# Decoder layer on one core: the end of the self-attention mixed with the expert weights and the start of the cross-attention, separate row scales for the second tile of rows, and the last weight column subtracted by GpSimd in the second turn

**Profile.** The page is one execution under the profiler, slowest core; times in us unless marked ns, Lnnn a source line. Parts: engine busy times, 40 slices in busy tenths (PEclk is TensorE's granted clock), DMA queues, the critical chain, the costliest instruction groups (busy, mean ns, idle before and its releaser), DMA issues.

```text
span 810.4 us, 20150 instructions
## 1 busy us (share of the span) xinstructions
PE 628.6 (78%) x6598; PEld 545.0 (67%) x6598; DVE 569.7 (70%) x1673; ACT 489.6 (60%) x994; POOL 492.3 (61%) x668
## 2 busy tenths in 40 slices
PE   1459889898873767999999999898598997877600
PEld 0148778777773645888888888787487886766500
DVE  3768888889882556677987977875477664777564
ACT  3746887788832426677777777576354553455514
POOL 5347778777752165463687778673467764666653
PEclk9669999999987958999999999999899998999955
DMA  6602112121111063344311010020132326221141
GB/s 182 170 4 27 22 23 23 23 23 19 23 21 20 0 243 143 152 179 165 127 33 33 17 37 20 19 61 23 42 89 86 101 86 175 64 80 56 56 114 52
DMA packets 115063, 57.40 MB, mean 71 GB/s; under 512 B 70945, under 2 KB 105441, under 8 KB 114977
## 3 DMA queue, kind: packets, MB, share of 16 engines
q1 hardware_dynamic: 105488, 26.49, 14.6%
q10 hardware_dynamic: 4496, 19.02, 6.0%
q0 software_dynamic: 4992, 10.76, 3.9%
HBM read 22.29 MB, written 33.96 MB: 69 GB/s over the span
## 4 chain that ended last, share of the span: by engine, by line
PE 33%; DVE 15%; ACT 6%; issue 6%; POOL 2%; DMA 1%; SPq 1%; ACTq 0%; DVEq 0%; POOLq 0%
PE PS L1114 11%; PE PS L1030 4%; PE PS L1040 3%; DVE W_raw L1967 3%; DVE bn L1670 2%; PE PS L1197 2%; PE PS L1180 2%; PE PS L1199 1%; PE PS L1198 1%; PE PS L1182 1%; PE PS L1181 1%; DVE W_raw L1962 1%; ACT W_raw L1408 1%; ACT W_raw L1485 1%; PE PS L1083 1%
## 5 line engine op out<-in xcount | busy, mean ns | idle before, releaser
L954 PE MATMUL PS<-prod,ident 128*128 128x144 f32 x1024 | 137.5, 294 | 16.9 <-DVE hctx L1702 16.5
L954 PEld LDWEIGHTS PS<-prod,ident 128*128 128x128 f32 x1024 | 131.5, 195 | 25.8 <-issue 21.9
L736 POOL TENSOR_TENSOR prod<-prod,v 128x2048 f32<-128x2048 f32 x32 | 117.5, 3672 | 25.5 <-ACT prod L1287 25.5
L1114 PE MATMUL PS<-W_raw 128*72 128x128 f32 x1024 | 125.6, 276 | 2.9 <-DVE att L1909 1.6
L834 POOL DMA_INDIRECT ys<-W_raw,ids x92 | 91.0, 989 | 59.2 <-ACT W_raw L1469 25.2
L1114 PEld LDWEIGHTS PS<-W_raw 128*72 128x72 f32 x1024 | 112.0, 144 | 8.3 <-issue 4.7
L1888 DVE TENSOR_REDUCE m<-PS 128x8 f32<-128x1024 f32 x64 | 77.9, 1217 | 45.5 <-PE PS L1040 45.5
L1967 DVE SCALAR_TENSOR_TENSOR W_raw<-PS,W_raw 128x512 f16<-128x512 f32 x92 | 60.5, 687 | 52.2 <-ACT W_raw L1459 50.7
L788 POOL DMA_INDIRECT xs<-Y,spot_u x64 | 63.7, 995 | 24.1 <-issue 17.3
L1720 DVE TENSOR_REDUCE PS<-pair_sq 128x128 f32<-128x1024 f32 x64 | 75.1, 1218 | 0.7 <-ACT pair_sq L1306 0.5
L1199 PE MATMUL PS<-W_lo,W_raw 128*128 x368 | 71.8, 224 | 0.0
(11 more groups left out here) (291 smaller groups left out, 1568.4 us busy)
## 6 DMA issues: line engine op xcount, KB each, us to landing
xs<-pad ACTq DMA_DIRECT2D x16, 1152.0 KB, 4.9
Y<-xs SPq DMA_DIRECT2D x46, 144.0 KB, 2.3
W_raw<-ys SPq DMA_DIRECT2D x16, 256.0 KB, 5.2
W_raw<-in_L_ffn_W_dram SPq DMA_DIRECT2D x1, 2048.0 KB
shuffle<-hctx SPq DMA_DIRECT2D x32, 64.0 KB, 3.0
Y<-shuffle SPq DMA_DIRECT2D x32, 64.0 KB, 1.8
cs<-in_ctx_dram SPq DMA_DIRECT2D x8, 256.0 KB, 4.1
out_dram<-W_raw SPq DMA_DIRECT2D x8, 256.0 KB, 2.3
```

What stands on the lines that cost most here:

```text
L736: pool.tensor_tensor(rows[:, :, 0:D].rearrange("p t (d h) -> p t d h", d=HD), a.broadcast_to((P, H, HD, H)), v.broadcast_to((P, H, HD, H)) ...
L954: last = pe.matmul(PS[:, 6, 0:TC], ident[:], prod2[:, i % 2, TC * t:TC * (t + 1)], start=(t == 0), stop=(t == H - 1))
L1114: last = pe.matmul(PS[0:HO, 7, a * P:(a + 1) * P], v_frame[:, i % 2, a, HO * n:HO * (n + 1)], PT[:, i % 2, 8 * a + n, :], start=(n == 0), ...
```

**Old kernel.**

| | before |
|---|---|
| median of 3 runs | 817.18 us (816.96 to 817.2) |
| the profiled execution's own time | 812.16 us |
| its span in the profile | 810.4 us |
| granted PE clock, mean | 0.917 of full speed |
| PE busy | 628.6 us (78%) |
| DVE busy | 569.7 us (70%) |
| ACT busy | 489.6 us (60%) |
| POOL busy | 492.3 us (61%) |

**Reference program.**

```python
# self-attention: bitlinear projections, then attention over the HEADS of one row
xq = act_quant(rmsnorm(x)); wq_ = weight_quant(w)            # per row: 127 / max|x|; ternary weights
scores = einsum('bshd,bstd->bsht', q, k) / Dh ** 0.5
ctx = einsum('bsht,bstd->bshd', softmax(scores), v)
ctx = swapaxes(ctx, 1, 2).reshape(B, S, D)                    # mixes rows and heads
x = layernorm(x + bitlinear(ctx, wo))
# cross-attention over the 128 rows of ctx_1024, 16 heads, with a mask
x = layernorm(x + xattn(ctx_1024, ctx_1024, x, mask, Wq, bq, Wk, bk, Wv, bv))
# mixture of experts
logits = einsum('bsd,ed->bse', tgt, Wr) + br
top_v, top_i = top_k(logits, 2); top_w = softmax(top_v)
h = relu(einsum('bsd,efd->bsef', tgt, W1) + b1)
o = einsum('bsef,edf->bsed', h, W2) + b2
x = layernorm(x + layer_norm(tgt + sum_e(o * router_w)))
```

**Modification.** The turns are cut into single slots, so that the last slots of part A, the eight experts' weights and the first six slots of part B can be put in any order on each engine. (1) The tail: they are interleaved, as listed below. (2) The row scales: tile 1 has its own squares, power and scales, and tiles 2 to 7 follow in pieces over turns 0 and 1; the small loads come behind x. (3) The largest weights are measured by DVE in turn 1 and no longer in turn 8; the maximum over the partitions is made with a PE transpose, a DVE reduction and a PE product and no longer with GpSimd's all-reduce. (4) W1's last column is subtracted in place by GpSimd in turn 1, in four pieces, and PE only transposes.

```diff
@@ PE @@
-                    pe.matmul(PS[:, banks[0], n * P:(n + 1) * P], W1_raw[:, c, :], ident[:], start=True, stop=False)
-                    pe.matmul(PS[:, banks[0], n * P:(n + 1) * P], w_last[:, c:c + 1].broadcast_to((P, P)), minus_ident[:],
-                              start=False, stop=True)
+                    pe.transpose(PS[:, banks[0], n * P:(n + 1) * P], W1_raw[:, c, :], ident[:])
...
-            turns(pe, 2, a_turn)
-            after(pe, z1_ready, T)
-            after(pe, s1_ready, B)
-            after(pe, hctx_ready, B)
-            pe.wait_ge(w_split, E)
...
-            unrolled_turns(2, b_turn)
+            pe.wait_ge(w_abs_ready, 1)
+            after(pe, pair_ready, 2 * B)
+            pe.transpose(PS[0:2, 4, 0:P], w_top_abs[:], ident[:]).then_inc(w_top_turned, 1)
+            one_slot(a_slot, T, 0)
+            expert(0)
+            pe.wait_ge(w_top_ready, 1)
+            pe.matmul(PS[:, 4, 0:2], ones[0:2, :], w_top_diag[:], start=True, stop=True).then_inc(w_top_spread, 1)
+            expert(1)
+            one_slot(a_slot, T, 1)
+            expert(2)
+            expert(3)
+            turn_y(T - 2)
+            one_slot(b_slot, 0, 0)
+            one_slot(a_slot, T, 2)
+            expert(4)
+            expert(5)
+            one_slot(a_slot, T, 3)
+            one_slot(b_slot, 0, 1)
+            expert(6)
+            expert(7)
+            one_slot(b_slot, 0, 2)
+            one_slot(b_slot, 0, 3)
+            turn_y(T - 1)
+            one_slot(b_slot, 1, 0)
+            one_slot(a_slot, T + 1, 2)
+            one_slot(b_slot, 1, 1)
+            cross_turns(b_slot, 1, 2)
@@ POOL @@
+            def center_weights(n):
+                pool.wait_ge(w1_measured, 1)
+                c = slice(E * FC // 4 * n, E * FC // 4 * (n + 1))
+                pool.tensor_tensor(W1_raw[:, c, :], W1_raw[:, c, :], bc(w_last[:, c], D), ALU.subtract).then_inc(w1_centred, 1)
...
+                if isinstance(u, int) and u == 1 and j > 0:
+                    center_weights(j - 1)
+                    if j == 3:
+                        center_weights(3)
...
-                    if isinstance(u, int) and u == T and j == 3:
-                        pool.wait_ge(w_abs_ready, 1)
-                        pool.partition_all_reduce(w_top_abs[:], w_top_abs[:], P, bass.bass_isa.ReduceOp.max
-                                                  ).then_inc(w_top_ready, 1)
@@ ACT @@
+            act.wait_ge(x1_in, 16)
+            x_squares(TB, 2 * TB)
...
-                        x_squares(TB, B)
+                    x_squares(2 * TB * j, 2 * TB * (j + 1))
@@ DVE @@
+                if first:
+                    if j == 1:
+                        dve.wait_ge(x_rms, 2)
+                        x_scales(TB, 2 * TB)
+                        largest_x(2 * TB, 5 * TB)
+                    if j == 2:
+                        largest_x(5 * TB, B)
+                    if j == 3:
                         center_router()
...
+                if isinstance(u, int) and u == 1:
+                    if j == 0:
...
+                        place_biases()
+                        largest_weights(0)
-                    if isinstance(u, int) and u == T and j == 1:
-                        largest_weights(0)
-                    if isinstance(u, int) and u == T and j == 1:
+                    if j == 1:
+                        dve.wait_ge(x_rms, 3)
+                        x_scales(2 * TB, B)
                         largest_weights(1)
-                    if isinstance(u, int) and u == T and j == 2:
+                    if j == 2:
                         largest_weights(2)
-                    if isinstance(u, int) and u == T and j == 3:
-                        weight_scales()
...
+            one_slot(a_slot, T, 0)
+            join_largest()
+            weight_scales()
+            low_weights(0)
+            low_weights(1)
+            one_slot(a_slot, T, 1)
+            low_weights(2)
+            low_weights(3)
+            one_slot(b_slot, 0, 0)
+            one_slot(a_slot, T, 2)
+            one_slot(a_slot, T, 3)
+            low_weights(4)
+            low_weights(5)
+            one_slot(b_slot, 0, 1)
...
+            spread_biases()
+            cross_turns(b_slot, 1, 2)
```

More of the change, by code:

```diff
@@ L432, in tile, with one_slot, cross_turns, turns @@
             return bass.ds(TB * t, TB)
[L434 to L439, removed]
+        def one_slot(slot, u, j):
+            slot(u, u % 2, lambda l: 0 <= u - l < T, j)
+        def cross_turns(slot, u, j):
+            for n in range(TB * u + j, TB * (T + 2)):
+                one_slot(slot, n // TB, n % TB)
+        def turns(eng, lag, slot, chain=None, steps=0):
             for u in range(lag):
-                body(u, u % 2, lambda l, u=u: 0 <= u - l < T)
+                for j in range(TB):
+                    one_slot(slot, u, j)
             with eng.Fori(0, (T - lag) // 2) as pair:
@@ L449, in turns @@
                 for v in range(2):
-                    body(2 * pair + (lag + v), (lag + v) % 2, lambda l: True)
+                    for j in range(TB):
+                        slot(2 * pair + (lag + v), (lag + v) % 2, lambda l: True, j)
             if chain:
@@ L544, in _, with a_slot @@
             bcast_dma(sp, bet[:], beta, xw_in)
[L547 to L565, removed]
+            def a_slot(u, parity, there, j):
+                l, i = divmod(j - 4, TB)
+                l = -l
+                if there(l):
+                    b = TB * (u - l) + i
+                    after(sp, hctx_ready, b + 1)
+                    sp.dma_start(shuffle[batch(u - l, i)].rearrange("a h s d -> s (a h) d"),
+                                 hctx[:, i % 2, :].rearrange("p (h d) -> p h d", h=H)).then_inc(shuffled, 16)
+                    after_dma(sp, shuffled, b + 1)
+                    sp.dma_start(Y[:, batch(u - l, i), :],
+                                 shuffle[batch(u - l, i)].rearrange("a h (q r) d -> (h q) a (r d)", r=D // HD)
+                                 ).then_inc(y_in, 16)
+            turns(sp, 2, a_slot)
+            sp.dma_start(cs[:], ctx_1024[0:TB].rearrange("b s d -> s b d")).then_inc(ctx_in, 16)
+            for j in range(TB):
+                one_slot(a_slot, T, j)
+            with sp.Fori(1, T) as t:
                 after(sp, cT_psum, t)
@@ L762, in invert_roots @@
+            turns(pool, 2, a_slot, ch, A_POOL_STEPS)
             def invert_roots(u):
@@ L827, in _ @@
-            unrolled_turns(2, b_turn)
+                if route_turn(u - 1):
+                    if j == 0:
+                        number_rows(u - 4)
+                    for a in range(2):
+                        post_rows(u - 4, j, a)
+                k = TB * u + j - 1
+                if j == 3 and there(2) and not (isinstance(u, int) and u == T + 1):
+                    invert_roots(u)
+                l, i = divmod(j - 1, TB)
+                if there(-l):
+                    after(pool, split_ready, k)
+                    after(pool, high_ready, k + 1)
+                    for side in range(2):
+                        ch(pool.tensor_tensor(heads(qk_rest[:, side]), heads(qk_f[:, i % 2, side]),
+                                              slots(i, side, 4, 5)[:, :, 0, :], ALU.subtract))
+                    ch.settle()
+                    pool.tensor_tensor(QK[:, i, 1, :, 6 * HD], ones[:, 0:H],
+                                       mask_neg[:, batch(u + l, i)].broadcast_to((P, H)), ALU.mult)
+                    for side, (first, end, by) in enumerate(((1, 4, 2), (0, 2, 1))):
+                        for s in range(first, end, by):
+                            ch(pool.tensor_scalar(slots(i, side, s, s + 1)[:, :, 0, :],
+                                                  heads(qk_rest[:, side]), 1.0, None, ALU.mult))
+                    ch.settle()
+                    for side, low in enumerate((5, 2)):
+                        last = pool.tensor_tensor(slots(i, side, low, low + 1)[:, :, 0, :], heads(qk_rest[:, side]),
+                                                  slots(i, side, 1, 2)[:, :, 0, :], ALU.subtract)
+                        if side == 0:
+                            ch(last)
+                    last.then_inc(split_ready, 1)
@@ L982, in _, with turn_y @@
-            turn_x(0)
-            turns(pe, 2, a_turn)
-            after(pe, z1_ready, T)
-            after(pe, s1_ready, B)
-            after(pe, hctx_ready, B)
-            pe.wait_ge(w_split, E)
+            def turn_y(t):
+                after(pe, yq_ready, t + 1)
+                after(pe, xqT_ready, min(t + 3, T + 1) if isinstance(t, int) else t + 3)
+                for i in range(TB):
+                    last = pe.transpose(PS[:, 7, i * 64:i * 64 + 64].bitcast(BF16), yq[:, i, :], ident16[:])
+                last.then_inc(yqT_psum, 1)
@@ L991, in turn_tile @@
+            turn_x(0)
+            turns(pe, 2, a_slot)
             def turn_tile(t):
@@ L1154, in _ @@
-            unrolled_turns(2, b_turn)
```

(188 more changed lines are left out.)

897 lines of the change are left out of this document (373 added, 524 removed).

**After the run.** Run time went down by 2.9%.

| | before | after |
|---|---|---|
| median | 816.96 us (811.18 to 818.96, 10 runs) | 790.97 us (789.11 to 795.41, 9 runs) |
| ratio to before | | 0.9708, 95% interval 0.9677 to 0.974 |
| the profiled execution's own time | 812.16 us | 793.5 us |
| its span in the profile | 810.4 us | 791.8 us |
| granted PE clock, mean | 0.917 | 0.915 |

The change makes the kernel faster by 2.9%. Executions of one kernel scatter by 6 to 8 us, in two groups: before, three took 811.2 to 811.9 us and seven 816.8 to 819.0; after, six took 789.1 to 791.7 us and three 793.8 to 795.4. The traced execution of before (812.16 us) belongs to the shorter group and that of after (793.5 us) to the longer one. So the two traces differ by 18.6 us and the medians by 26, and no trace shows where the other 7.4 us are.

A forecast was written before the change was run, and what follows sets the result against it. TensorE was taken to bound part A's steady turns and part B from 320 us, no engine between 243 and about 320 us. Tail 28 + 4 - 6 = 26, start 1: 817.2 - 26 - 1 = 790 us, range 777 to 804.

The forecast's parts named there:

- Where the change acts: Between the last self-attention product (243 us) and full part B (about 320 us): no engine full, weights wait for last tile's quantisation.
- that term: Tail: part B's fill runs under the weights and the drain; about 28 of 77 us go, including TensorE's idle 13.43 us.
- The 28 and the 6: Tail: 28 us gained by mixed order, minus-identity products included; 6 us given back by in-order queues and extra part A slots.
- The maxima out of turn 8: Tail: weight maxima leave turn 8, 9 us of VectorE, of which perhaps 4 us were on the path.
- The start: Start of part A: tile 1 about 7 us sooner, 6 us back in turn 1, about 1 us less.
- The first term: Start: with scales of its own, tile 1 comes about 7 us sooner, no longer behind a 4.84 us power of 28 columns.
- the second: Turn 1: 9 us of maxima, half held by VectorE's slack, beside 7.3 us of GpSimd subtractions; 6 us back.

**Why the prediction was right.**

The forecast was 790 us (777 to 804) and the kernel takes 790.97 us. The main cause is the end of the self-attention. From GpSimd's product of batch 28 to the start of part B's ninth VectorE reduction over scores, where part B's slots are full, the traced execution takes 95.2 us where it took 115.6: 20.3 us less, more than the 18.6 between the two spans, since the experts' stage gives 1.6 back. The mixed order makes half of it or more. With the tail put back in its old order and all else left changed, the kernel took 804.3 us, 13.4 more, and the ninth reduction came 10.4 us later.

- Where the change acts was right. It was said that no engine is full between 243 and 320 us, because the weights wait for the last tile's chain and part B for both. TensorE is now full from about 300 us. With only part B's first slots put back behind part A the kernel took 802.5 us and the ninth reduction came 7.5 us later, so the larger part of the order's gain is part B's filling under the drain. The 2.9 us left to the early weights are not clear of the scatter.
- The size of that term was too large. The order and the missing products (those that subtracted W1's last column on TensorE) were to take 28 us away, and waits of one engine's list on another were to give 6 back, 22 us in all. With both the old order and the column's products on TensorE put back, the kernel took 808.0 us, 17.1 more, and the ninth reduction came 16.7 us later, 6.3 of them by the products. The 28 and the 6 were not measured apart. One such wait is in the trace: the last tile's row scales stand behind part B's split in GpSimd's list, ScalarE waits 3.38 us for them (at most 2.2 of it by the split), and TensorE's wait for the rounded rows fell from 13.43 to 6.99 us and did not go. TensorE also ran at half its clock from 285 to 295 us still (0.50).
- TensorE's clock blurs these sizes. In the changed kernel's trace the last 64 self-attention products took 12.46 us; in a kernel with the same instructions there they took 9.82 us, in four others 9.7 to 10.0 and in one 12.7. An estimate from these numbers: at the same clock the order is worth about 13 us and not 10.4, and the products about 6 us beside the mixed tail as in the old one. The medians, 13.4 us for the order, say the same.
- The maxima out of turn 8 were to bring 4 us. With the old order and the products both put back, 4.3 us are left by the traces and 8.7 by the medians, for the maxima, for the missing all-reduce and for the start together. These were not parted, so the 4 us are neither shown nor refuted.
- The start: tile 1 was to come 7 us sooner, by scales of its own that no longer wait for a power over 28 columns, and 6 us were to be given back in turn 1. The net was right, 0.7 us for a forecast of 1, but both terms were too small by more than half: batch 2 came 15.3 us sooner and 15.2 were gone at batch 6. The first term missed a wait. The tile's rounded rows were ready at 45.70 us and TensorE began only at 50.45, because it waited for the placing of the biases, which the change has also moved. In the second it was taken for granted that VectorE's slack would hold half of the 9 us of maxima. They stand in front of the operations that free TensorE, and a wait of 5.30 us there is followed by 32 products at 5.99 us and not 4.16.
- What was overlooked altogether: GpSimd's long instructions hold up short VectorE operations. With the maxima cut to 128 elements a row and nothing else changed, the kernel took 789.3 us and batch 8 came only 1.1 us sooner, since now four operations on 24 columns, 0.17 to 0.18 us each otherwise, took 8.1 us beside GpSimd's subtractions and products. With the maxima cut and the subtractions taken off GpSimd too, batch 8 came 7.3 us sooner. So the start's lead is eaten by either load, and half of it is kept without both. The column's subtraction on GpSimd still pays as the kernel stands: with it back on TensorE the kernel took 796.4 us and the ninth reduction came 4.5 us later.
- The agreement to 1 us is largely luck. The two traced executions differ by 18.6 us and the medians by 26; the forecast's terms were off to both sides, and the other 7.4 us lie in executions that were not traced. The experts' stage gave 1.6 us back between the traces; why stays open.

**What to carry to other kernels.**

Where two stages meet and neither fills an engine, interleave the second's filling with the first's drain; here the order alone brought 10 to 13 us of a stretch of 77. A landmark in the next stage's full part leaves out the scatter behind it: from the ninth to the last of part B's reductions all eight traces took 226.2 to 227.1 us. It does not leave out the scatter before it, 2.4 us here between two kernels with the same instructions, so compare the durations of the same instructions too before a difference of 2 or 3 us is put down to an edit. Work moved into a filling stage isn't free because its engine is not full there: ask which small operation behind it frees the bound engine. Before work is moved to GpSimd, look which short VectorE operations will run beside it.

**What the runs showed of the hardware.**

Some short VectorE operations last until GpSimd's running instruction ends. Operations of the kinds tensor_tensor, scalar_tensor_tensor and tensor_scalar on 2 to 24 float32 columns in SBUF, 0.17 to 0.18 us with GpSimd idle, took 1.11, 1.81, 3.25, 1.93 and 2.59 us beside it, and each ended within 0.05 us of its end. The same is in the trace of before:

```profile
38.08 3.67 POOL L736 TENSOR_TENSOR prod<-prod,v 128x2048 f32<-128x2048 f32 x1
38.16 3.63 DVE L1556 TENSOR_TENSOR clip<-amax,rms 128x28 f32<-128x28 f32 x1 [0.52 <-POOL rms L710]
...
46.97 3.13 DVE L1590 COPY w_last<-W_raw 128x32 f32<-128x32 f32 x1
```

Reductions were not held: two over 1,024 columns took 2.34 us beside a GpSimd product and 2.34 us with GpSimd idle. Nor was a reciprocal of 24 columns (0.30 us in both cases), nor a copy of one column (0.14 us beside a product, at 67.52 us of after). The Trainium skill, page "SBUF — State Buffer", section "SBUF: two separate sides", says that GpSimd and VectorE share one pair of ports under an exclusive lock, taken for a whole instruction by GpSimd or by a VectorE instruction that runs in a 2-port mode or, against a GpSimd instruction that reads SBUF, has two SBUF inputs. With that rule the traces agree, with waits that last to the end of GpSimd's instruction; which mode the held copy and tensor_scalar ran in, the traces do not show.

TensorE's clock: after waits of 5.30 and 4.09 us its 32 products took 5.99 and 5.73 us, with a granted clock of 0.50 in their first part (53 to 56 and 71 to 74 us); after one of 1.19 us they took 4.16 us at a clock of 1.00. The same wait does not always cost the same: after 4.63 us idle the same 32 products took 6.75 us in one trace and 5.66 in another. The granted clock of 285 to 295 us after, and of 290 to 295 us before, was 0.50, the lower of its two levels (1.2 GHz).

GpSimd's power took 1.01 us for 4 columns, 4.16 for 24 and 4.84 for 28, so about 0.16 us a column.
